# Gated delta network on one core: the inverse's corner block turned on VectorE instead of the whole inverse on TensorE

### What is the reference?

```python
def step(Sst, inp):
    q_t, k_t, v_t, a_t, b_t = inp
    Sst = Sst * a_t[..., None, None]
    kv = jnp.einsum('bhd,bhde->bhe', k_t, Sst)
    delta = (v_t - kv) * b_t[..., None]
    Sst = Sst + jnp.einsum('bhd,bhe->bhde', k_t, delta)
    o_t = jnp.einsum('bhd,bhde->bhe', q_t, Sst) * scale
    return (Sst, o_t)
```

### What was edited?

After level 5, VectorE turns only the 32 by 32 block that level 5 has made new and level 6 reads, in each head, from `inv_t` straight into `inv`. The eight transposes of `inv_t` on TensorE, their use of bank Y and the two copies on ScalarE are gone. The first product of level 6 waits for VectorE's turn instead of ScalarE's copy.

```diff
@@ -458,7 +458,7 @@
         for g in range(NG):
-            uses[f"Y{g}"] = [("Y4", g), ("Y5", g), ("T5", g), ("Y6", g)]
+            uses[f"Y{g}"] = [("Y4", g), ("Y5", g), ("Y6", g)]
             uses[f"Z{g}"] = [(f"Z{l}", g) for l in LV]
@@ -469,6 +469,7 @@
         squares_turned = [s.sem(f"squares_turned{g}") for g in range(NG)]
+        corner_turned = [s.sem(f"corner_turned{g}") for g in range(NG)]
@@ -710,7 +711,7 @@
                             elif l == FIRST + 1:
                                 pe.wait_ge(squares_turned[g], TPB * b + c + 1)
                             else:
-                                wait_drained(pe, f"T{l - 1}", g, b, c)
+                                pe.wait_ge(corner_turned[g], TPB * b + c + 1)
@@ -746,13 +747,6 @@
-                def turn_w(l):
-
-                    if cur:
-                        for g in range(NG):
-                            wait_drained(pe, f"Z{l}", g, b, c)
-                            fill(f"T{l}", g, b, c, turn(inv_t[c % 2][g]))
-
@@ -763,7 +757,6 @@
                 high(5)
                 both("z")
-                turn_w(5)
                 both("q_t", "o_t")
                 low(6)
@@ -806,12 +799,6 @@
-                def whole(l):
-                    if cur:
-                        for g in range(NG):
-                            wait_full(act, f"T{l}", g, b, c)
-                            nc.scalar.activation(flat(inv[g]), bank[f"Y{g}"][:, :], ACT.Copy).then_inc(drained[f"Y{g}"], 1)
@@ -855,7 +842,6 @@
                 copy_out("z", ahead, z_s[other], ACT.Silu)
-                whole(5)
                 copy_out("q_t", ahead, q_t)
@@ -1072,6 +1058,9 @@
                             if l == FIRST:
                                 wait_drained(dve, f"Z{l}", g, b, c)
                                 nc.vector.transpose(flat(inv[g]), flat(inv_t[c % 2][g])).then_inc(squares_turned[g], 1)
+                            else:
+                                wait_drained(dve, f"Z{l}", g, b, c)
+                                nc.vector.transpose(inv[g][32:HALF, :, 0:32], inv_t[c % 2][g][0:32, :, 32:HALF]).then_inc(corner_turned[g], 1)
```

### What did one profiled run look like?

The page is one execution under the profiler, slowest core; times in us unless marked ns, Lnnn a source line. Parts: engine busy times, 40 slices in busy tenths (PEclk is TensorE's granted clock), DMA queues, the critical chain, the costliest instruction groups (busy, mean ns, idle before and its releaser), DMA issues. The chain is left out here.

```text
span 4767.3 us, 76315 instructions
## 1 busy us (share of the span) xinstructions
PE 3589.5 (75%) x23124; PEld 2859.0 (60%) x23124; DVE 2713.6 (57%) x5496; ACT 1865.5 (39%) x5731; POOL 1598.2 (34%) x1427
## 2 busy tenths in 40 slices
PE   3699999999999999999998563777824437538776
PEld 1478777878778777877787351555612225325554
DVE  5476666676676666666676455422148965462221
ACT  2455555555555555555554331122322132302222
POOL 0223232333323232333322000577714420006777
PEclk9799999999999999999999685788957659657888
DMA  1322222222222222222221103122220000122223
GB/s 45 89 59 59 61 68 65 59 60 64 60 59 59 61 68 64 59 60 63 61 59 45 40 17 99 28 35 36 38 45 0 0 5 0 37 79 35 36 36 37
DMA packets 512776, 232.40 MB, mean 49 GB/s; under 512 B 217858, under 2 KB 488194, under 8 KB 512387
## 3 DMA queue, kind: packets, MB, share of 16 engines
q1 hardware_dynamic: 467042, 193.79, 15.7%
q0 software_dynamic: 45056, 33.59, 5.2%
q10 hardware_dynamic: 288, 0.13, 0.0%
HBM read 149.57 MB, written 77.86 MB: 48 GB/s over the span
## 5 line engine op out<-in xcount | busy, mean ns | idle before, releaser
L622 PE MATMUL gd_W<-gd_w_all,gd_ht 128*128 128x512 f32 x1024 | 497.7, 609 | 33.1 <-POOL gd_ht L879 19.8
L891 POOL TENSOR_TENSOR gd_delta_d<-gd_decay_b,gd_end_decay 128x512 f32<-128x512 f32 x128 | 186.8, 1475 | 873.2 <-DVE gd_decay_b L1006 872.8
L792 ACT ACTIVATE gd_q_s<-gd_W 128x512 f32<-128x512 f32 x128 | 76.3, 597 | 727.6 <-PE gd_W L622 727.5
L676 PE MATMUL gd_W<-gd_wo,gd_o_t 128*128 128x128 f32 x1024 | 182.1, 351 | 148.9 <-DVE gd_attn_t L973 148.9
L622 PEld LDWEIGHTS gd_W<-gd_w_all,gd_ht 128*128 128x128 f32 x1024 | 180.2, 197 | 166.3 <-issue 131.9
L610 PEld LDWEIGHTS gd_Y<-gd_inv,gd_neg_lt 128*128 128x128 f32 x2048 | 243.9, 192 | 31.9 <-issue 31.9
L676 PEld LDWEIGHTS gd_W<-gd_wo,gd_o_t 128*128 128x128 f32 x1024 | 167.8, 257 | 157.4 <-issue 152.9
L613 PEld LDWEIGHTS gd_Z<-gd_inv_t,gd_y_s 128*128 128x128 f32 x2048 | 243.8, 192 | 30.1 <-issue 30.1
L610 PE MATMUL gd_Y<-gd_inv,gd_neg_lt 128*128 128x128 f32 x2048 | 249.5, 275 | 1.2 <-DVEq L783 1.2
L1458 POOL DMA_INDIRECT moe_acc<-moex_made,moex_token x128 | 217.7, 1701 | 81.3 <-DVE moex_made L1603 43.1
L1458 POOL DMA_INDIRECT out_x<-moe2x_made,moe2x_token x128 | 217.4, 1699 | 79.0 <-DVE moe2x_made L1603 39.4
(11 more groups left out here) (436 smaller groups left out, 9808.0 us busy)
## 6 DMA issues: line engine op xcount, KB each, us to landing
gd_alpha<-alpha_dram SPq DMA_DIRECT2D x64, 512.0 KB, 3.6
neg_dram<-gd_neg_lt SPq DMA_DIRECT2D x128, 256.0 KB, 2.4
gd_inv<-inv_dram SPq DMA_DIRECT2D x64, 512.0 KB, 4.3
gd_inv_t<-inv_dram SPq DMA_DIRECT2D x64, 512.0 KB, 5.6
inv_dram<-gd_base_w SPq DMA_DIRECT2D x128, 64.0 KB, 2.6
moe_rows<-nm_stage SPq DMA_DIRECT2D x32, 256.0 KB, 2.3
gd_base_a<-neg_dram SPq DMA_DIRECT2D x64, 64.0 KB, 2.8
moe_acc<-m_X SPq DMA_DIRECT2D x1, 4096.0 KB
```

The costliest lines, as they stand in the source:

```text
L622: nc.tensor.matmul(bank[bank_of(name, g)][:, :], ht[:, :], w_all[:, n, g * 512:(g + 1) * 512], start=True, stop=True).then_inc(filled[bank ...
L676: last = nc.tensor.matmul(bank[bank_of("out", 0)][:, 0:D], o_t[g][:, h, :], wo[:, g * HG + h, :], start=(g + h == 0), stop=(g == NG - 1 an ...
L792: nc.scalar.activation(flat(dest[g]), bank[bank_of(use, g)][:, :], func).then_inc(drained[bank_of(use, g)], 1)
L891: tt(delta_d[g][:, :, :], delta[g][:, :, :], bc(end_decay[c % 2][:, g, :], P), ALU.mult).then_inc(made["delta_decayed"], 1)
```

### What were the times without the change?

| | |
|---|---|
| time, median of 3 runs | 4773.33 us (4762.82 to 4776.16) |
| profiled execution, its own time | 4769.09 us |
| its span | 4767.3 us |
| mean granted TensorE clock | 0.858 |
| PE (TensorE matmul) busy | 3589.5 us, 75% |
| DVE (VectorE) busy | 2713.6 us, 57% |
| ACT (ScalarE) busy | 1865.5 us, 39% |
| POOL (GpSimd) busy | 1598.2 us, 34% |

### Did it help?

Run time went up by 1.3%.

The changed kernel takes 4831.23 us (4830.74 to 4831.92) against 4774.74 us before: slower by 1.26%, ratio 1.0126, 95% interval 1.0111 to 1.0141 (by the two medians alone the ratio is 1.0118). The profiled execution has a span of 4830.1 us, and its mean granted clock is 0.842 where it was 0.858. In the loop, from 400 to 2350 us, it is 0.93 where it was 0.96.

The account below looks back on a forecast made before the run. In the delta-rule loop, VectorE's chain was taken to bound the step, with TensorE's output product waiting 2.4 us for it. 4773 + 6 (turns) + 20 (clock) gave about 4797 us, taken as 4793, range 4764 to 4822.

Parts of the forecast that it names:

- The saving: Delta-rule loop, ahead of the output product: eight transposes, about 0.87 us a step, and two ScalarE copies removed, only lengthening TensorE's wait.
- VectorE's turns: Two added turns in VectorE's chain, 0.2 us each; the first fits a 0.44 us wait, 0.1 us a step remains: 6 us.
- the clock's term: Output product after TensorE's wait: a gap growing from 2.4 to 3.2 us costs clock, about 0.3 us a step, 20 us.
- The way to the other side: VectorE's wait not complete in every tile position: half of 0.87 us saved in 64 steps, 28 us, 4745 us; faster 0.12.

### Why the direction was right and the size wrong

The prediction was 4793 us, within 4764 to 4822; the change took the kernel from 4774.7 to 4831.2 us.

**The saving was rightly written off.** The prediction said that the transposes taken from TensorE would only lengthen its wait for VectorE, ahead of the output product (the sixteen matmuls of `o_t` with `wo`), to about 3.2 us. The wait went from 2.40 to 2.99 us a step on average. TensorE did 512 matmuls less and no step ended earlier for it: where a step ran at full clock, its usual length was 37.24 us in the kernel before and 37.25 in the changed one with sixteen unread transposes put inside the wait.

**VectorE's turns cost about as little as the prediction had them cost.** VectorE now turns the new 32 by 32 blocks, once for each group of heads. The prediction put a turn at 0.2 us and the rest that stays at 0.1 us a step, 6 us in all. A turn measured 0.301 us, but in the steps read VectorE's chain from level 5's first block write to the masked query products stayed at 10.7 us. The first turn used VectorE's wait for the second group's product, and the delay of the second was given back by the scaling of o, which ends with GpSimd's work however early it starts (0.95 us instead of 1.43). With both turns added to the kernel before, unread, it was slower by only 0.12% (0.02 to 0.21), some 6 us.

**The failed step is the size of the clock's term.** The prediction took the clock's price, 1.15 us a step on the output product, to grow in proportion to the wait, and put that at 0.3 us a step and 20 us. By its own rule it would have been 0.38 us and 25 us (1.15 x 0.8 / 2.4), its terms add up to 4799 us and not 4797, and 4793 was then taken because the term was uncertain. The term measured 0.95 us a step and 57 us. Two things were wrong in it. First, the price doesn't follow the wait in proportion, since it is paid in some passes and not in others: the sixteen output matmuls take 2.05 us at full clock and up to 3.78 us at half, and the average wait of 2.40 us before left 26 of the 64 tiles at full clock, the average wait of 2.99 us after only 3. The mean of 347 ns was a mixture of fast, slow and some mixed passes, and what grew was the share of the slow ones. Second, only the output product was counted. The delta product behind it (with the inverse, sixteen matmuls too) slowed as well, by 0.29 us a step beside the output product's 0.66.

**The main cause** is thus TensorE's clock: with the transposes gone, TensorE stands idle longer ahead of the output product, and that product then runs below full clock, wholly or in part, in 61 of 64 tiles where it was 38; it and the delta product behind it take 0.95 us a step longer, on the path that sets the step, which is 57 us in all. The granted clock in the loop fell from 0.96 to 0.93. Put back alone, to be read by nobody, the eight transposes brought the changed kernel from 4831.2 to 4775.8 us. Eight and sixteen useless transposes inside the wait brought it to 4748.0 and 4727.5 us, with the output product at full clock in 45 and 63 of 64 tiles.

**The way to the other side** that the prediction named, half of the transposes' 0.87 us saved in each step for 4745 us because TensorE might not wait for VectorE in every tile, did not come about: the wait is there in all tiles but the last two.

**What stays open.** Every run that changed the wait changed TensorE's work around it too, so the runs don't part a longer wait from less work around it. Nor do they show why, at waits of 2.25 and of 2.89 us alike, one pass ran at full clock and the next at half. With the transposes back, the kernel is still 0.24% (0.12 to 0.35) slower than before; VectorE's turns alone gave 0.12%, and no run takes ScalarE's two copies alone. The kernel before itself varied from 4760 to 4776 us, and the changed kernel was not measured again beside the experiments.

### What carries over to other kernels?

Work that hides in a wait of TensorE is not free to remove: if the wait ahead of products on the critical path grows, they may run at half clock, and less work takes longer. Price it by the share of passes that run slow, from the durations of the same product pass by pass, since a mean such as 347 ns hides fast and slow passes (2.05 and up to 3.78 us for sixteen matmuls). Where another engine sets the step and TensorE must wait, useless matmuls inside the wait can pay: here sixteen of them gained 2.1% on the changed kernel, and the result was 0.7% faster than the kernel before the change.

### What did the runs show of the hardware?

- A wait of 2.25 us was followed by full clock in some passes (2.05 us for sixteen 128x128 matmuls) and by half in others (3.5 to 3.8 us), in the same loop with the same work ahead of it. With an average wait of 1.1 us the output product ran at full clock in 63 of 64 tiles, with 1.98 in 45, with 2.40 in 26, with 2.99 in 3. Within the kernel before, though, waits of 2.89 us gave full clock as often (6 of 15) as those of 2.25. The Trainium skill ("TensorE: Matmul & The Clock Gate", section "HAM oscillation — how this bites in real kernels") tells of a loop in which TensorE's wait for a DMA makes it throttle anew in each pass. The traces here agree in kind, with a wait for VectorE in its place, but not in each pass: 61 of 64 after the change, 38 before.
- VectorE's turn of 32 x 128 elements took 0.301 us, one of 128 x 512 0.711 us: a quarter of the elements in a row (and of the partitions), but 42% of the time.
